# Block 0 and the last two of 32 token blocks as programs of their own, in a two-layer kernel on one core

## What was changed

Block 0 gets a list of its own on each engine (`first_block`). Its x is loaded into the keys' buffers (xk), which are idle then, so that block 1's x goes into the x buffer at once; some of the low parts move from DVE to POOL, and the low parts of the later weights are made in quarters. The last step and the rest of block 31 become one list per engine (`finale`), in which block 31's second layer is interleaved with block 30's. There the products use all eight banks, and block 31 has buffers of its own: its mixed keys in x, its gate's second half in the projection weights, z in the attention's high part, its gate rows and results in the attention's values. The last tile of block 31 is finished on DVE, without a residual and a shift on POOL. The steps between, blocks 1 to 29, keep their order.

```diff
+FINALE = [(name, back, first + i, bank + i) for name, back, first, n, bank in [
+    ("WO", 1, 0, 4, 0), ("T", 1, 0, 4, 0), ("K", 1, 0, 4, 0), ("WO", 0, 0, 4, 4), ("R", 1, 0, 2, 0), ("V", 1, 0, 2, 2),
+    ("T", 0, 0, 4, 4), ("R", 1, 2, 2, 0), ("V", 1, 2, 2, 2), ("K", 0, 0, 4, 4), ("R", 0, 0, 4, 0), ("V", 0, 0, 4, 4)]
+    for i in range(n)]
...
+        def inputs(s):
+            return (xk_hi, xk_lo, xk_f) if s.first() else (x_hi, x_lo, x_f)
...
+        def mixed(s):
+            return (x_hi, x_lo, x_f) if s.last() else (xk_hi, xk_lo, xk_f)
...
-        def steps(eng, step, last_block, last_half):
-
-            for s in range(per_batch - 1):
+        def steps(eng, first_block, step, finale):
+
+            first_block(Step(per_batch, s=0, blocks=blocks))
+            for s in range(1, per_batch - 1):
                 step(Step(per_batch, s=s, blocks=blocks))
...
-            step(Step(per_batch, s=blocks - 1, blocks=blocks))
-
-            last_block(Step(per_batch, s=blocks, blocks=blocks))
-            last_half(Step(per_batch, s=blocks + 1, blocks=blocks))
+
+            finale(Step(per_batch, s=blocks - 1, blocks=blocks))
...
+            def first_block(s):              # SP
+                load_first(s)
+                load_xT(s.back(-1))
+                load_weight(W_WO)
+                load_weight(W_K)
+                load_rows(s, 0)
+                load_weight(W_R)
+                load_weight(W_V)
...
+            def first_block(s):              # POOL
+                weight_A_low(1, 0)
...
+                weight_A_low(2, 2)
+                att(s, 0)
+                att_low(s, 0)
+                x_low(s.back(-1), 0)
...
+                x_low(s.back(-1), 3)
+                weight_low(W_WO, 2)
+                att(s, 3)
+                weight_low(W_WO, 3)
+                att_low(s, 2)
+                att_low(s, 3)
...
             def step(s):                     # POOL
...
+                if s1.first():
+                    weight_low(W_K, 0)
+                    weight_low(W_V, 0)
+                    weight_low(W_R, 0)
+                    weight_low(W_R, 1)
+                    weight_low(W_R, 2)
+                    weight_low(W_R, 3)
+                    weight_low(W_K, 1)
...
+            def first_block(s):              # DVE
+                weight_A_low(0, 0)
+                x_low(s, 0)
...
+                gamma_minus1()
+                denominator(s, 0)
+                numerator(s, 0)
+                denominator(s, 1)
+                numerator(s, 1)
+                denominator(s, 2)
+                numerator(s, 2)
+                denominator(s, 3)
+                numerator(s, 3)
...
+            def finale(s):                   # DVE
...
+                denominator(s, 3)
+                numerator(s, 3)
+                begin_sum(s, 0)
+                begin_sum(s, 1)
+                statistics(s, 0, 0, sum_rows, ready['WO'])
+                key_low(s1, 0)
+                key_low(s1, 1)
+                key_low(s1, 2)
+                key_low(s1, 3)
...
+                statistics(s, 1, 0, result_rows, y2_made)
+                statistics(s, 1, 1, result_rows, y2_made)
+                last_rows(s)
...
+            def last_rows(s):                # DVE
...
+                dve.scalar_tensor_tensor(out=rows, in0=rows, scalar=1.0, in1=psum_of(s, "V", tile)[:],
+                                         op0=ALU.add, op1=ALU.mult).then_inc(last_gated, 1)
...
+                dve.tensor_tensor(like_z(s, rows), like_z(s, rows), z_rows(s, tile), ALU.add).then_inc(last_sum, 1)
...
+                dve.bn_stats(st[:, 1, tile], rows).then_inc(last_stats, 1)
...
+                dve.tensor_scalar(rows, rows, mv[:, 1, tile, 0:1], rstd[:, 1, tile:NT], ALU.subtract, ALU.mult)\
+                    .then_inc(last_out, 1)
...
+            def first_block(s):              # PE
+                write_columns()
+                project(s, 0, 0)
...
+                project(s, 3, 2)
...
+            def finale(s):                   # PE
...
+                project(s, 3, 2)
+                keys(s1)
+                receptance(s1, 0)
+                attention_out(s, 0)
+                attention_out(s, 1)
+                values(s1, 0)
+                transposes(s)
+                receptance(s1, 1)
+                values(s1, 1)
+                keys(s)
+                receptance(s, 0)
+                receptance(s, 1)
+                values(s, 0)
+                values(s, 1)
```

More of the change, by code:

```diff
@@ L54, in first_of_batch, with first, last, in_finale @@
         return self.s % self.per_batch == 0
-    def odd(self):
-        return self.s % 2
+    def first(self):
+        return self.batch is None and self.s == 0
+    def last(self):
+        return self.batch is None and self.s == self.blocks - 1
+    def in_finale(self):
+        return self.batch is None and self.s >= self.blocks - 2
     def block(self):
@@ L281, in step @@
                 load_rows(s, 0)
[L282 to L288, removed]
+                load_xT(s.back(-1))
+                store(s1, 0)
+            def finale(s):
+                s1, s2 = (s.back(1), s.back(2))
                 load_rows(s1, 1)
                 store(s2, 1)
+                load_rows(s, 0)
+                load_rows(s, 1)
+                store(s1, 1)
                 store(s1, 0)
-            def last_half(s):
-                store(s.back(2), 1)
-            steps(sp, step, last_block, last_half)
+                store(s, 0)
+                store(s, 1)
+            steps(sp, first_block, step, finale)
             for tile in range(NT):
@@ L348, in mixed_gate_low @@
-                pool.tensor_tensor(xr_lo[:], xr_f[:], xr_hi[:], ALU.subtract).then_inc(xr_lo_made, 1)
-            def residual(s, half):
[L351 to L354, removed]
-            def step(s):
-                s1, s2 = s.back(1), s.back(2)
-                first = s.batch is None and s.s == 0
+                pool.wait_ge(xr_hi_made, s.count(NH, half + 1))
@@ L397, in last_block, with x_high @@
                 inverse_std(s1, 0, 1)
+                att(s, 0)
+                att_low(s, 0)
+                att(s, 1)
                 mixed_keys_low(s1)
+                att_low(s, 1)
+                att(s, 2)
+                att_low(s, 2)
                 mixed_gate_low(s1, 0)
+                att(s, 3)
+                att_low(s, 3)
+                inverse_std(s, 0, 0)
+                inverse_std(s, 0, 1)
                 mixed_gate_low(s1, 1)
+                mixed_keys_low(s)
                 residual(s1, 0)
+                mixed_gate_low(s, 0)
+                residual(s1, 1)
                 inverse_std(s1, 1, 0)
[L404 to L408, removed]
+                mixed_gate_low(s, 1)
+                inverse_std(s1, 1, 1)
+                residual(s, 0)
+                residual(s, 1)
+                inverse_std(s, 1, 0)
+                inverse_std(s, 1, 1)
+                last_factor(s)
+            steps(pool, first_block, step, finale)
         @block.scalar
         def _(act):
[L412 to L417, removed]
+            def x_high(s, c):
+                if s.first():
+                    act.wait_ge(x_first[c], 16)
+                else:
+                    act.wait_ge(x_loaded[c], s.count(16, 0))
+                if s.batch is not None or s.s > 1:
+                    act.wait_ge(r_ready, s.back(1).count(NC, NC))
+                hi, _, value = inputs(s)
+                act.activation(hi[:, c], value[:, c], ACT.Copy).then_inc(x_hi_made, 1)
             def weight_A_high(i):
@@ L439, in exp_gate @@
             def exp_gate(s, c):
-                wait(act, r_ready, s.count(NC, c + 1))
+                act.wait_ge(r_ready, s.count(NC, c + 1))
+                if s.first() and c == 0:
+                    act.wait_ge(s_dvec, 3)
                 wait(act, att_made, s.count(NC, c - 1))
@@ L458, in previous_keys @@
             def previous_keys(s):
-                wait(act, ready["V"], s.count(NT, 0))
+                if s.last() or s.first():
+                    act.wait_ge(r_ready, s.count(NC, NC))
+                else:
+                    wait(act, ready["V"], s.count(NT, 0))
+                _, _, value = mixed(s)
                 for c in range(NC):
-                    wait(act, zT_copied, s.count(NC, c + 1))
-                    act.activation(xk_f[:, c], zT[:, c, 0:TB], ACT.Copy, scale=om_mu[:, 1, c:c + 1])\
+                    act.wait_ge(zT_copied, s.count(NC, c + 1))
+                    act.activation(value[:, c], zT[:, c, 0:TB], ACT.Copy, scale=om_mu[:, 1, c:c + 1])\
@@ L480, in normalise_sum @@
                                    bias=shift[:, 0, tile:tile + 1], scale=rstd[:, 0, tile:tile + 1]).then_inc(z_made, 1)
             def normalise_result(s, half):
-                wait(act, ln_shift[1], s.count(NH, half + 1))
-                for tile in range(HT * half, HT * half + HT):
```

(211 more changed lines are left out.)

628 lines of the change are left out of this document (357 added, 271 removed).

## The program it belongs to

```python
r, k, v = split(x @ W_rkv + b_rkv); r = sigmoid(r); k = exp(k); kv = k * v
u1, u2 = scan(lam, kv), scan(lam, k)            # y[t] = lam * y[t-1] + u[t], along the sequence
att = (u1 + gamma * kv) / (u2 + gamma * k + 1e-6) * r
x = layernorm(x + att @ W_o + b_o)
xr = mu_r * x + (1 - mu_r) * x_prev;  xk = mu_k * x + (1 - mu_k) * x_prev      # x_prev: one token back
x = layernorm(x + sigmoid(xr @ W_r.T) * (square(relu(xk @ W_k.T)) @ W_v.T))
```

## Where the time went without the edit

| | |
|---|---|
| median of three executions | 2562.32 us (2560.85 to 2562.44) |
| the profiled execution | 2561.6 us, its span 2559.8 us |
| busy share: PE, PEld, DVE, ACT, POOL | 98%, 81%, 79%, 50%, 48% |
| chain that ended last | PE 96%, DVE 1%, ACT 1%, POOL 1%, issue 1% |
| mean granted clock of TensorE | 0.992 |

### Profiler output for the unedited kernel

One profiled execution on the slowest core, in us unless ns is written; L12 is line 12 of the kernel. 1 busy time (PEld: TensorE's weight loads), 2 busy tenths in 40 slices (PEclk: granted clock), 3 DMA queues, 4 the chain that ended last, 5 costly groups with the idle time before them and its releaser, 6 DMA issues.

```text
span 2559.8 us, 32879 instructions
## 1 busy us (share of the span) xinstructions
PE 2511.2 (98%) x11268; PEld 2076.2 (81%) x11268; DVE 2020.1 (79%) x2698; ACT 1269.4 (50%) x2159; POOL 1221.5 (48%) x1102
## 2 busy tenths in 40 slices
PE   6999999999999999999999999999999999999996
PEld 4888888888888888888888888888888888888885
DVE  8878888778787787877787887878877888777772
ACT  4444455454554444554445554545544455545454
POOL 4454454445454545544454535455444545454552
PEclk8999999999999999999999999999999999999998
DMA  4011111011100111101111111111011111111100
GB/s 160 17 50 50 33 50 34 34 51 50 34 34 35 49 50 33 50 34 34 50 50 34 38 35 45 50 35 49 34 34 50 50 35 40 36 41 50 41 30 21
DMA packets 57784, 110.63 MB, mean 43 GB/s; under 512 B 7040, under 2 KB 7040, under 8 KB 57088
## 3 DMA queue, kind: packets, MB, share of 16 engines
q1 hardware_dynamic: 57600, 108.31, 12.5%
HBM read 74.73 MB, written 33.55 MB: 42 GB/s over the span
## 4 chain that ended last, share of the span: by engine, by line
PE 96%; DVE 1%; issue 1%; ACT 1%; POOL 1%; DMA 0%; ACTq 0%; SPq 0%; POOLq 0%; DVEq 0%
PE bankB L835 13%; PE bankA L825 13%; PE bankA L827 13%; PE bankA L826 13%; PE bankB L837 13%; PE bankB L836 13%; PE bankB L877 5%; PE bankB L878 5%; PE bankB L879 5%; PE bankB L856 2%; DVE x_lo L626 0%; DVE gate L667 0%; DVE att_f L678 0%; DMA x_f<-in_xT 0%; DVE gate L670 0%
## 5 line engine op out<-in xcount | busy, mean ns | idle before, releaser
L825 PE MATMUL bankA<-x_hi,wrkv_hi 128*128 128x512 f32 x1536 | 603.2, 393 | 18.8 <-DVE x_lo L626 18.8
L827 PE MATMUL bankA<-x_hi,wrkv_lo 128*128 128x512 f32 x1536 | 599.6, 390 | 0.0
L826 PE MATMUL bankA<-x_lo,wrkv_hi 128*128 128x512 f32 x1536 | 599.5, 390 | 0.0
L670 DVE RECIPROCAL gate<-gate 128x512 f32<-128x512 f32 x128 | 429.2, 3353 | 4.4
L320 POOL TENSOR_TENSOR att_f<-att_f,gate 128x512 f32<-128x512 f32 x128 | 214.4, 1675 | 319.8 <-DVE att_f L683 319.6
L825 PEld LDWEIGHTS bankA<-x_hi,wrkv_hi 128*128 128x128 f32 x1536 | 289.5, 189 | 80.6 <-issue 16.6
L827 PEld LDWEIGHTS bankA<-x_hi,wrkv_lo 128*128 128x128 f32 x1536 | 289.4, 188 | 60.7
L826 PEld LDWEIGHTS bankA<-x_lo,wrkv_hi 128*128 128x128 f32 x1536 | 289.7, 189 | 59.1
L344 POOL TENSOR_TENSOR xk_lo<-xk_f,xk_hi 128x512 fp32r<-128x512 f32 x128 | 173.8, 1387 | 263.8 <-ACT xk_hi L491 263.8
L348 POOL TENSOR_TENSOR xr_lo<-xr_f,xr_hi 128x1024 fp32r<-128x1024 f32 x64 | 179.4, 2804 | 225.3 <-ACT xr_hi L495 225.3
L329 POOL TENSOR_TENSOR ve<-mv,eps_ln 128x2 f32<-128x2 f32 x128 | 60.9, 476 | 458.9 <-DVE mv L696 455.1
(11 more groups left out here) (89 smaller groups left out, 5431.1 us busy)
## 6 DMA issues: line engine op xcount, KB each, us to landing
x_f<-in_xT SPq DMA_DIRECT2D x128, 256.0 KB, 4.0
y<-in_x SPq DMA_DIRECT2D x128, 256.0 KB, 2.7
out<-z SPq DMA_DIRECT2D x128, 256.0 KB, 2.1
wrkv_f<-in_w_rkv SPq DMA_DIRECT2D x3, 768.0 KB, 6.8
wo_f<-in_w_o SPq DMA_DIRECT2D x1, 1024.0 KB, 10.3
wr_f<-in_w_r SPq DMA_DIRECT2D x1, 1024.0 KB, 12.0
wk_f<-in_w_k SPq DMA_DIRECT2D x1, 1024.0 KB, 13.9
wv_f<-in_w_v SPq DMA_DIRECT2D x1, 1024.0 KB, 15.9
```

What stands on the lines that cost most here:

```text
L670: dve.reciprocal(gate[:, c % 2], gate[:, c % 2]).then_inc(rec_made, 1)
L825: pe.matmul(bank[:], w_hi, x_hi[:, h], start=(h == 0), stop=False)
L826: pe.matmul(bank[:], w_hi, x_lo[:, h], start=False, stop=False)
L827: last = pe.matmul(bank[:], w_lo, x_hi[:, h], start=False, stop=(h == NC - 1))
```

## Forecast, written ahead of the run

TensorE was taken to set the time in the middle, leaving only its idle time and slow clock at the two ends. Head 10, tail 15 and end 2 sum to 27 us of 2562, so about 2535 us, range 2526 to 2546.

## On the chip

The edit saved 1.0% of the run time.

| | before | after |
|---|---|---|
| median | 2562.36 us (2560.85 to 2562.44) | 2535.07 us (2534.01 to 2536.02) |
| ratio, 95% interval | | 0.9896 [0.9885, 0.9908] |
| the profiled execution, its span | 2561.6 us, 2559.8 us | 2535.74 us, 2533.9 us |
| mean granted clock | 0.992 | 0.996 |

A forecast was written before the change was run, and what follows sets the result against it.

The forecast's parts named there:

- The middle gives nothing: Middle steps: TensorE is busy 40.00 of 40.00 us at the full clock and the order stays, so nothing is taken.
- The tail gives 15 of 18 us: 2480 to 2540 us: block 30's products cover 14.3 us idle and some 4 us slow clock; 15 us taken.
- The end gives 2 us: Very end: the sum moves from POOL to DVE, on one tile instead of two; 2 us.
- The head gives 10 us: 40 to 80 us: POOL makes block 1's low parts, DVE's chain for block 0 stays; 10 of at most 23 us.
- The strongest way to the other side: Finale: TensorE waits 30 us for DVE's list, time about 2565 us; chance of slower by over 0.2%: 0.03.

## Afterwards

### Why the prediction of 2535 us was met, and where its reasoning missed

The kernel took 2535.07 us where 2535 was forecast. The main cause is that TensorE, busy without a break in the middle, idles less at both ends: 2.0 instead of 14.3 us from block 29's transposes to the last product, and 14.7 instead of 25.7 us up to block 0's transposes. The traces give 7.9 us in the head, 16.3 us in the tail and 2.0 us behind the last product, together 26.2 us, where the forecast had 10, 15 and 2. That the time was met so closely is in part luck: the head's term was too large and the tail's too small.

- *The middle gives nothing.* So it was: 2265.1 us against 2264.8 us from block 0's transposes to those of block 29.
- *The tail gives 15 of 18 us, for block 30's products cover block 31's chains.* It gave 16.3 us. Of these, 12.3 us are idle time that is gone, and 4.0 us come from the same matmuls running at the full clock. That it is cover was tested on one of the waits: with block 31's transposes put ahead of two of block 30's value products instead of behind them, and nothing else changed, a wait of 4.5 us came back and the kernel took 2541.8 us, 6.7 us more. The other waits were not tested one by one.
- *The end gives 2 us.* The stretch from the last product to the end fell from 8.6 to 6.6 us. With the last tile finished like the others it was 9.1 us, and the kernel took 2538.97 us.
- *The head gives 10 us, because POOL makes block 1's low parts and DVE's chain for block 0 is what stays.* This step failed. With the old tail and the new head the kernel took 2553.36 us, 8.8 us less than before, so the size was near; the reason was not. The size also lacked a term: the idle time fell by 10.9 us, but the same 281 matmuls took 3.0 us longer, for from 36 us on 28 of them ran at the lower clock (1.2 instead of 2.4 GHz), 15 before. With those low parts put back on DVE, in their old place, the kernel took 2533.51 us; with block 1's x in addition fetched as late as before, 2533.46 us. Neither the move to POOL nor the early x is the source. The forecast read 8.2 us of low parts in DVE's timeline as DVE's own work. They were mostly waiting. One of the four took 5.00 us, and ended 0.55 us after a 4.96 us subtraction that POOL had begun half a microsecond before it, the low part of 128x2048 weights. The two ahead of it took 1.61 and 1.75 us, and each of them, too, ended 0.55 us after a subtraction that POOL had begun before it; the fourth, with POOL idle, took 0.68 us. In the old kernel with only that POOL instruction moved, the longest part took 1.76 us and the kernel 2559.33 us, 3.1 us less. The Trainium skill's page "SBUF — State Buffer", section "Who interferes with whom", states that a VectorE instruction with two SBUF inputs contends with a GpSimd instruction that reads SBUF, that the contention is for an exclusive lock, and that the order of issue decides who blocks. The trace agrees: 5.00 us beside POOL's 4.96, 0.68 us alone.
- *What the head's gain is made of.* With the low parts on DVE, they end at 54.4 us instead of 65.6. Of these 11.2 us, 4.9 come from DVE's last reciprocal ending at 52.1 instead of 56.9 us, for the changed kernel gives POOL projection weights' low parts and DVE's first scan starts at 14.8 instead of 18.8 us; 6.4 come from the parts themselves, 2.43 instead of 8.81 us. The second was tested on its own in part, by the one moved instruction. The first was read from the trace and not tried alone; nor was the early x tried without the other new lists.
- *What stays in the head.* In the changed kernel not DVE's chain, but POOL's order. TensorE waited 4.0 us for the last low part of the projection weights, which stood behind block 1's x, and later 4.7 us for low parts of that x. With the weights' part moved ahead, block 0's transposes came at 84.1 instead of 87.9 us and the median was 2532.79 us. TensorE's idle time did not fall by that (15.4 instead of 14.7 us), but its matmuls took 4.5 us less, 6 of them at the lower clock from 36 us on instead of 28. DVE's chain comes next: in that run POOL waited 3.1 us for DVE's third numerator ahead of block 1's last low parts, and the attention's low part was ready at 64.8 us, just when TensorE wanted it. The forecast had that chain end 12 us earlier than before; the numerator ended 10.1 us earlier (57.6 against 67.7 us), the last attention part 6.0 us (65.5 against 71.5 us).
- *The strongest way to the other side,* TensorE waiting 30 us in the finale for DVE's list, did not come: all its waits there are 1.9 us. DVE ended block 31's last reciprocal at 2458.6 us, and the low parts of block 30's keys, which stand behind it, at 2474.5 us, 1.9 us before TensorE began the products that need them.

### What to carry to other kernels

Where a matmul engine is full in the middle, count its idle time at both ends: the products of the last but one block can cover the chains of the last, and one exchanged pair of neighbours in the list shows whether they do. Before an elementwise instruction is moved to another engine because it looks long, compare it with the same instruction elsewhere in the trace; if it takes 0.7 us there and 5 us here, look at what POOL runs beside it. Long POOL instructions over SBUF may be cut into pieces, or put where DVE runs an operation with one input; neither was tried alone here. Beside four pieces of 128x512 on POOL, a two-input DVE instruction of the changed kernel took 1.39 us, where it takes 0.69 alone; in the kernel before, a reciprocal, which has one input, took 3.35 us beside a POOL instruction of 4.95 us, as long as in the middle of the kernel.

### What was unexpected in the hardware

A POOL instruction of 5 us lengthened a two-input instruction of DVE that began beside it: a subtraction from 0.68 to 5.00 us in the kernel before, a scan from 1.28 to 5.62 us, beside the next POOL instruction of that length, once the first was moved behind. Moving it changed which one was lengthened.

The head of one and the same list is not the same in every execution. Four traces with the changed head have block 0's transposes at 86.1, 87.1, 87.9 and 88.5 us. The granted clock differs; the changed kernel, from 0 to 50 and from 50 to 90 us:

```profile
0.00:50.00 50.00, 39.92 (x152) 32.23 (x153) 36.89 (x42) 22.71 (x30) 28.25 (x27) 0.93 0.56 205
50.00:90.00 40.00, 35.33 (x148) 28.38 (x147) 31.49 (x34) 16.94 (x23) 33.82 (x27) 0.87 0.09 27
```

and the kernel with the new head and the old tail:

```profile
0.00:50.00 50.00, 38.84 (x154) 31.20 (x154) 37.71 (x44) 24.38 (x34) 28.19 (x27) 0.97 0.55 205
50.00:90.00 40.00, 35.56 (x152) 29.11 (x153) 32.51 (x34) 17.08 (x24) 35.22 (x28) 0.91 0.10 27
```

After its waits of 4 us TensorE runs at a half clock (1.2 instead of 2.4 GHz) for a while, one matmul in 0.43 us instead of 0.23, and how many run so changes from run to run: 19, 23, 28 and 28 from 36 us on in these four traces, in the order of the times above. Differences of a microsecond or two in the head of a single trace are therefore no finding.
